# Linear attention and mixture of experts: another order inside the attention iteration, first norms made several at a time, and idle products at the start

**Profiler page.** How to read it: one execution, slowest core, us unless ns; L and a number is a source line. 1 busy time by engine, 2 the same in 40 slices (tenths; PEclk the granted TensorE clock), 3 DMA queues, 4 the chain that set the end, 5 groups by cost and what they waited for, 6 DMA issues and landing times.

```text
span 451.3 us, 8706 instructions
## 1 busy us (share of the span) xinstructions
PE 395.4 (88%) x2294; PEld 284.4 (63%) x2294; DVE 378.1 (84%) x1394; ACT 300.3 (67%) x704; POOL 293.7 (65%) x311
## 2 busy tenths in 40 slices
PE   2788999998999898889989999999999999999830
PEld 1467777777777777455556555777776768655420
DVE  4666999999999988997979888878778788888987
ACT  3567888788777776545767877787768677754310
POOL 4000477777777777777667777777767576766950
PEclk9989999999999999999999999999999999999975
DMA  8990127223222224941386767886887776118975
GB/s 234 310 200 25 49 76 173 74 77 94 78 78 79 70 79 140 318 133 51 93 272 181 201 169 219 270 255 217 274 265 252 264 213 211 42 53 339 384 234 163
DMA packets 61458, 77.94 MB, mean 173 GB/s; under 512 B 8928, under 2 KB 42592, under 8 KB 61408
## 3 DMA queue, kind: packets, MB, share of 16 engines
q1 hardware_dynamic: 52960, 59.92, 44.9%
q0 software_dynamic: 8448, 17.45, 11.3%
HBM read 50.45 MB, written 26.72 MB: 171 GB/s over the span
## 4 chain that ended last, share of the span: by engine, by line
PE 40%; DVE 38%; SPq 8%; issue 8%; DMA 3%; ACT 3%; DVEq 0%; ACTq 0%
PE bank L1136 19%; PE bank L1157 7%; PE bank L1131 6%; DVE acc L640 4%; PE bank L1002 3%; DVE stats L591 3%; DVE a_all L629 2%; DVE r_idx L667 2%; DVE mv L596 2%; DVE stats L584 2%; SPq L319 2%; DMA arena<-wpack 2%; DVE act L790 2%; SPq L320 2%; DVE lin L782 2%
## 5 line engine op out<-in xcount | busy, mean ns | idle before, releaser
L934 POOL DMA_INDIRECT res<-o_sb,ids_of x136 | 135.8, 998 | 52.9 <-issue 39.3
L928 POOL DMA_INDIRECT disp<-ynb_all,slot x96 | 95.5, 995 | 72.5 <-DVE slot L699 45.1
L1136 PE MATMUL bank<-xT,wt 128*128 128x512 f32 x160 | 75.4, 593 | 1.6 <-DMA wt<-wpack 1.6
L1136 PE MATMUL bank<-ynT,shared_w 128*128 128x512 f32 x128 | 59.1, 596 | 0.0
L520 ACT ACTIVATE o_sb<-o_sb,xg_all 128x128 f32<-128x128 f32 x136 | 43.1, 389 | 0.2
L790 DVE SCALAR_TENSOR_TENSOR act<-lin,glu 128x512 f32<-128x512 f32 x50 | 39.6, 792 | 1.6
L1136 PEld LDWEIGHTS bank<-xT,wt 128*128 128x128 f32 x160 | 27.3, 191 | 20.9 <-issue 15.8
L928 POOL DMA_INDIRECT disp<-xg_all,slot x32 | 32.0, 1000 | 9.8 <-issue 9.4
L511 ACT ACTIVATE glu<-gate_act 128x512 f32<-128x512 f32 x50 | 31.3, 626 | 9.4 <-DVE gate_act L772 9.3
L1136 PEld LDWEIGHTS bank<-ynT,shared_w 128*128 128x128 f32 x128 | 22.5, 190 | 19.6 <-issue 19.6
L505 ACT ACTIVATE xT<-bank 128x512 f32<-128x512 f32 x34 | 20.3, 597 | 16.4 <-PE bank L1002 15.9
(11 more groups left out here) (218 smaller groups left out, 998.3 us busy)
## 6 DMA issues: line engine op xcount, KB each, us to landing
wt<-wpack SPq DMA_DIRECT2D x20, 386.0 KB, 3.8
arena<-wpack SPq DMA_DIRECT2D x20, 386.0 KB, 4.1
xg_all<-disp SPq DMA_DIRECT2D x25, 260.0 KB, 4.1
ynb_all<-wpack SPq DMA_DIRECT2D x16, 386.0 KB, 4.1
acc<-in_x SPq DMA_DIRECT2D x16, 256.0 KB, 5.4
arena<-res SPq DMA_DIRECT2D x8, 512.0 KB, 5.8
xg_all<-res SPq DMA_DIRECT2D x8, 512.0 KB, 5.9
out<-acc SPq DMA_DIRECT2D x16, 256.0 KB, 4.0
```

Source lines behind the costliest of these rows:

```text
L928: pool.indirect_dma_start(out=disp, out_offset=bass.IndirectOffsetOnAxis(ap=slot[:, n, k, c:c + 1], axis=0), in_=ynb[b][:, k, c], in_offse ...
L934: pool.indirect_dma_start(out=res, out_offset=bass.IndirectOffsetOnAxis(ap=ids_of[:, j % 16, c:c + 1], axis=0), in_=o_sb[j % NO][:, c], in ...
L1136: pe.matmul(bank[k][:], w[:, k * P:(k + 1) * P], x, start=True, stop=True).then_inc(up_mm, 1)
```

**Timings so far.**

| | us |
|---|---|
| median of three runs | 453.42 |
| profiled execution, its own time | 453.0 |
| profiled execution, its span | 451.3 |
| TensorE (PE) busy | 395.4 (88%) |
| VectorE (DVE) busy | 378.1 (84%) |
| ScalarE (ACT) busy | 300.3 (67%) |
| GpSimd (POOL) busy | 293.7 (65%) |

**Task.**

```python
x = x + attn(layernorm(x))
x = x + ffn(layernorm(x))

def attn(h):                          # per batch, in chunks of 128 tokens
    q = elu(h @ Wq.T + bq) + 1; k = elu(h @ Wk.T + bk) + 1; v = h @ Wv.T + bv
    A = tril(q_i @ k_i.T)             # chunk i
    num = A @ v_i + q_i @ kv_sum; den = A.sum(-1) + q_i @ key_sum + 1e-6
    key_sum += k_i.sum(); kv_sum += k_i.T @ v_i
    return (num / den) @ Wo.T + bo

def ffn(h):
    scores = softmax(h @ gate_w.T); idx = top_k(scores + gate_b, 2)
    a_e = swiglu((h @ w1_e.T + b1_e) * (h @ w3_e.T + b3_e)); y_e = a_e @ w2_e.T + b2_e
    return sum(scores[idx] * y_e over the two experts) + shared(h)   # shared: the same form
```

**Change tried.** Within an iteration the calls are put in another order on TensorE, ScalarE and VectorE: `features` is split into a key part and a query part, the logits of batch i - 3 come in iteration i rather than at the end of the iteration before, and the mask (`diagonal`) stands behind the routing's choice and the residual. First norms are made in rounds by the list `AHEAD`: rounds 2 to 5, in iterations 0 to 3, make those of batches 2 to 12, and rounds 6 to 8 one each; later rounds hold a second norm alone. Scales and shifts have a place for every norm, so that two waits go, and the epsilon goes into the logarithm's bias and a Newton step instead of an instruction of its own. TensorE does 10 products of the identity before the weights of the attention are waited for, and 8 more before the first transposes. The statistics of batch 0 come before VectorE waits for the constants. The first three parts of the first tile table come one iteration later, and its fourth part moves to unit 3. Places and logits of the last three batches move by one product or so behind the loop.

```diff
+AHEAD = [[0], [1], [2, 3, 4], [5, 6, 7], [8, 9, 10], [11, 12], [13], [14], [15]]
...
+        rounds = [[(1, r - 3)] * (r >= 3) + [(0, n) for n in (AHEAD[r] if r < len(AHEAD) else [])] for r in range(NB + 3)]
...
-                act_e.activation(log_ve[:, has], ve[:, has], ACT.Ln).then_inc(log_done, 1)
+                act_e.activation(log_ve[:, 0:len(rounds[r])], mv[:, has, :, 1], ACT.Ln, bias=ln_eps[:]).then_inc(log_done, 1)
...
 # ScalarE
             for i in range(NB):
-                feature(i)
+                feature_k(i)
+                seed_of(i + 1)
+                feature_q(i)
                 if i >= 1:
                     to_state(i - 1)
+                if i >= 3:
+                    route_exp(i - 3)
+                if i + 1 < NB:
+                    norm1(i + 1)
+                to_v1(i)
                 if i >= 2:
                     norm2(i - 2)
-                to_v1(i)
                 if i + 1 < NB:
-                    norm1(i + 1)
+                    to_xnT(i + 1)
+                to_pairs(i)
                 if i >= 2:
                     to_ynT(i - 2)
-                if i + 1 < NB:
-                    to_xnT(i + 1)
-                seed_of(i + 2)
-                to_pairs(i)
-                if i >= 2:
-                    route_exp(i - 2)
-
+            seed_of(NB + 1)
             to_state(NB - 1)
+            route_exp(NB - 3)
...
 # VectorE
             def norm_stats(r, part):
+                for k, (second, n) in enumerate(rounds[r]):
+                    if second == part:
+                        if second:
+                            dve.wait_ge(y_ready, n + 1)
+                        else:
+                            dve.wait_ge(x_loaded[n], 16)
+                        for c in range(CH):
+                            i = dve.bn_stats(stats[:, k, c], acc[:, CH * n + c])
+                        if part == 1 or (r < 3 and k == len(rounds[r]) - 1):
+                            i.then_inc(norm_step, 1)
                 if part == 1:
+                    dve.wait_ge(norm_step, 2 * r + 1)
+                    for k in range(len(rounds[r])):
                         for c in range(CH):
+                            i = dve.bn_aggr(mv[:, norms_of(r).start + k, c], stats[:, k, c])
                     i.then_inc(norm_step, 1)
-                    dve.wait_ge(norm_step, 3 * r + 2)
-                    dve.tensor_scalar(ve[:, has], mv[:, has, :, 1], LN_EPS, None, ALU.add).then_inc(norm_step, 1)
...
+            norm_stats(0, 0)
+            norm_stats(0, 1)
             dve.wait_ge(c_loaded, 32)
...
             for i in range(NB):
+                features_k(i)
+                rsqrt(i + 1)
+                if i >= 3:
+                    route_logits(i - 3)
+                features_q(i)
+                norm_stats(i + 2, 0)
                 if i >= 3:
                     route_choice(i - 3)
-                norm_stats(i + 2, 0)
-                features(i)
+                if i >= 1:
+                    residual(i - 1)
+                diagonal(i)
                 if i >= 3:
                     route_place(i - 3)
-                if i >= 1:
-                    residual(i - 1)
                 norm_stats(i + 2, 1)
-                diagonal(i)
-                rsqrt(i + 2)
-                if i >= 2:
-                    route_logits(i - 2)
-                if i >= NB - HELD + 2:
-                    table(0, [i - (NB - HELD + 2)])
-
+                if i >= NB - HELD + 3:
+                    table(0, [i - (NB - HELD + 3)])
+
+            rsqrt(NB + 1)
+            route_logits(NB - 3)
...
 # TensorE
+            def stay_awake(n):
+                for _ in range(n):
+                    pe.matmul(bank[5][:, 0:P], ident[:], ident[:], start=True, stop=True)
+
+            pe.wait_ge(pool_const, 5)
+            stay_awake(10)
             pe.wait_ge(aw_loaded, 16)
             pe.wait_ge(dve_const, 1)
-            pe.wait_ge(pool_const, 5)
...
+            stay_awake(8)
             turn_xn(0)
             for i in range(NB):
-                project(i)
+                project_kq(i)
                 if i >= 3:
-                    place(i - 3)
+                    logits(i - 3)
+                if i >= 1:
+                    sum_state(i - 1)
+                project_v(i)
                 if i >= 1:
                     numerator(i - 1, 0)
                     numerator(i - 1, 1)
-                if i >= 2:
-                    turn_yn(i - 2)
                 if i + 1 < NB:
                     turn_xn(i + 1)
                 scores(i)
+                if i >= 3:
+                    place(i - 3)
                 if i >= 2:
-                    logits(i - 2)
+                    turn_yn(i - 2)
+            logits(NB - 3)
             sum_state(NB - 1)
```

**Forecast.** VectorE was taken to bound attention iterations, TensorE close behind; after the change TensorE would bound near 9.24 us. Savings of 8.6 + 0.9 + 2 less 1 and 1.5 make 9 us: 444.5 us forecast, range 439.5 to 450, 0.87 faster.

**Effect.** Faster: a run takes 2.8% less time than it did.

The changed kernel takes 440.26 us, the median of four runs (439.47 to 441.65), against 453.34 us before: a ratio of 0.9715, 95% interval 0.969 to 0.974. It is 13.1 us faster. The profiled execution took 439.47 us.

What follows compares the result with a forecast made beforehand.

Steps and rivals of the forecast that it cites:

- VectorE sets the pace before the change: Middle of the attention stage: VectorE, busy 18.10 of 20 us, sets the 10.31 us iteration, with TensorE close behind.
- An iteration of 9.35 us from taking work off VectorE: Iterations 7 to 15: without the epsilon addition and a first norm, an iteration falls from 10.31 to about 9.35 us.
- TensorE bounds near 9.24 us: Iterations 7 to 15: TensorE's busy share, 17.93/20 of 10.31 us, limits an iteration to 9.24 us.
- 8.96 us for VectorE: Iterations 7 to 15: VectorE's 10.31 us less 0.17 epsilon, 0.86 statistics and 0.32 aggregation.
- The mask behind choice and residual as a danger: Attention loop: next key projection waits for the later mask; at 10.6 us an iteration, sixteen end 5 us later, time 458 us.
- the sum: Whole kernel: 8.6 + 0.9 + 2 - 1 - 1.5 = 9 us saved.
- 2 + 0.9 - 1 = 1.9 us: Early iterations: 0 to 2 gain about 2 us, 4 to 6 about 0.3 us each, iteration 3 loses about 1 us.
- 8.6 us for nine iterations: Iterations 7 to 15: going from 10.31 to about 9.35 us each saves about 8.6 us.
- a loss behind the loop: After the attention loop: routing batch 13 later costs some 1.5 us.
- A warmer TensorE at the start: Iterations 0 to 2: with a shorter chain through the keys, a warmer TensorE (granted clock 0.83 there) gains about 2 us.
- The expert stage follows: Expert stage: it follows TensorE and starts and ends earlier by the summed gain, 9 us.
- let GpSimd catch up with its producer: Expert stage: GpSimd's sends start little earlier, but its scatters catch up by 334.60 us; nine output buffers cover the lag.

**Why the prediction was right, and what it attributed wrongly.**

**The main cause.** The new order of the calls, together with the regrouped norms, shortened what one key product waits for after the last: an iteration takes 9.10 us instead of 10.42 us in iterations 7 to 15. Before, the chain of an iteration was VectorE's own program, one call behind the other, with 0.24 us of ScalarE; now only a loop over three engines is left (key product, features, the routing's choice, residual, mask, next key product), 9.08 us long, with TensorE's own program close behind at 8.78 us. With the first norms one batch at a time in the new order the kernel took 443.25 us, so 10.0 of the 13.1 us come without the regrouping; with the regrouping in the old order it took 449.45 us, a gain of only 3.8 us. Both kept the small edits, of which the idle products made no difference that can be told and the others were not tested alone. The order is the larger part, and in the iteration the two help each other: with the small edits kept, the iteration is 9.86 us (order alone) or 10.18 us (regrouping alone), 0.56 and 0.24 us less than before, and with both 1.32 us less. In the total they do not: 10.0 and 3.8 us add to 13.8 us; the small edits count in both, and the regrouping costs time in the first iterations. Which of the moved calls matter most was not tested apart.

**VectorE sets the pace before the change: right.** The chain of waits of the kernel before runs through VectorE's program, and three more products an iteration on TensorE changed its time by a factor of 1.0003 (0.9984 to 1.0022).

**An iteration of 9.35 us from taking work off VectorE: nearly right in size, wrong in its reason.** The prediction subtracted 1.35 us (a first norm and the epsilon) from VectorE's 10.31 us and took the rest for granted. That step failed: in the old order, with just that work gone, VectorE was busy 16.71 instead of 18.10 us in 20 us, and the iteration was still 10.18 us. A second loop of nearly the same length stood behind VectorE's: features, second norm's copy, values' copy and next first norm's copy on ScalarE, then transposes, scores, logits and key product on TensorE. The new order puts the first norm's copy ahead of the other two on ScalarE, and on TensorE the transposes of the second norm and the logits elsewhere; in the two kernels with the new order whose chains are shown, this loop no longer appears. The Trainium skill (Perfetto Trace Analysis, Identifying the Most-Contended Engine) says to optimise first the engine with the highest occupancy; here that picked the right engine, VectorE at 18.10 of 20 us, but relieving it alone paid 0.24 of 1.35 us an iteration.

**TensorE bounds near 9.24 us: too high, and not the bound.** The prediction took TensorE's busy share before the change (17.93 of 20 us) for the length of its program. Three added products, 0.67 us, made the iteration 9.45 us with TensorE never idle, so its program is 8.78 us without them; the 9.08 us of the changed kernel are set by the wait for the mask. That 9.35 us came near 9.08 us is in part luck: the two terms that gave it, 8.96 us for VectorE and 9.24 us for TensorE, are not what the iteration waits for. The same section of the Trainium skill warns that the busy time of TensorE's products is not a good measure of its headroom; the trace agrees in this: 19.87 of 20 us still hid 0.3 us an iteration.

**The mask behind choice and residual as a danger: the mechanism was right, the size too large.** The prediction feared that the next key product's wait for the mask would make a loop of 10.6 us. It is indeed this loop that sets the pace: 9.9 us an iteration with the new order and single norms, and 9.08 us in the changed kernel, where each key product of iterations 8 to 15 starts 0.15 us after the mask's end. It is also why the regrouping pays at all: it takes one norm's statistics, 0.79 us, out of this loop.

**The size.** 9 us were forecast and 13.1 us measured, inside the range, and the error is in two terms. Up to iteration 7 the sum had 2 + 0.9 - 1 = 1.9 us, and 5.4 us were measured: 0.9 us ahead of iteration 0, 4.0 us in iterations 0 to 2 (forecast 2 us), a loss of 0.5 us in iteration 3 (forecast 1 us) and 1.0 us in iterations 4 to 6. Some of this is the profiled execution's own: the kernel before with the added products, whose program is the same up to iteration 7, got there at 83.42 us and not at 84.58 us, since its iteration 1 took 9.43 us and not 10.43 us; by that execution the early gain is 4.2 us. From iteration 7 on the sum had 8.6 us for nine iterations; 10.6 us were measured over the eight up to the start of iteration 15, as before they took 10.42 and not 10.31 us, and now 9.10 and not 9.35 us. The first unit's products start 182.47 - 165.17 = 17.3 us earlier, so nearly nine such iterations gave 11.9 us; at the first tile 14.1 us are left, a loss behind the loop of 3.2 us where 1.5 us were forecast.

**A warmer TensorE at the start: no gain.** Part of the 2 us that were forecast for iterations 0 to 2 was put down to it. Without the idle products the kernel took 440.31 us, the same within the noise. They shorten the first key and query products from 2.07 and 1.91 us to 1.12 and 1.02 us, but then TensorE stands idle for 2.49 us, its granted clock falls to 0.50 (1.2 GHz), and the scores of iteration 0 are slow instead. The early gain comes mostly from the order: iterations 0 to 2 together take 27.4 us in the changed kernel, 27.3 us without the idle products and 30.0 us in the old order with all the other edits, against 31.4 us before (30.3 us in the other execution).

**The expert stage follows: right.** It was to start and end earlier by what the attention stage gains. 14.09 us at the first tile became 13.6 us at the end. The prediction let GpSimd catch up with its producer; it hardly does now, with 0.3 us of waiting over 136 scatters where it had 13.5 us, and nothing is seen to wait for it.

**What to carry to other kernels.**

When an engine's program is the chain, look for the second loop before counting what taking work off it gives: here VectorE's program (10.4 us), a loop of ScalarE's copies and TensorE (10.2 us), the mask's loop with a first norm in it (9.9 us) and without (9.1 us), and TensorE's program (8.8 us) lay close behind one another. A chain view names what ended last. Where two things end within 0.1 us of each other, add a little work to the one and see whether all of it shows in the time, and look whether the next start keeps a fixed distance from the end of the other. In a software pipeline of in-order engines, put first on each engine what the next iteration's chain waits for, and behind it what merely has to be done in this iteration. Work that is moved to earlier iterations is paid there, and counts only net: 6.1 us gained late, 2.5 us paid in the iterations that took it.

**What the runs showed of the hardware.**

The granted clock of a stretch can read 1.00 while products take twice as long. Without the idle products the stretch from 12 to 16 us reads 1.00, and the key and query products in it took 2.07 and 1.91 us; with them the same products took 1.12 and 1.02 us, also at 1.00. The first record of the clock in that trace lies at 16.39 us, so the 1.00 ahead of it is no reading, and the products that start from 18.47 us on are fast. Early in a trace the durations have to be read as well. The Trainium skill (TensorE: Matmul & The Clock Gate, What's actually happening) says that the engine's default state is throttled and activity releases it; the durations agree with that, the clock's row does not show it. The same page (Seeing it yourself) says that the clock's trace events have been observed to be unreliable; here the events that were recorded agree with the durations.

Early idle products did not keep the clock up. After them and the projections of iteration 0 TensorE stood idle for 2.49 us, and read 0.50 (1.2 GHz) from 18 to 20 us. Nor are they the condition for it: the kernel before has none, stood idle for 2.22 us before its transposes at 20.29 us, and reads 0.50 from 22 to 24 us. The changed kernel without them, with 1.33 us of idle time before the same transposes, reads 1.00 from 18 to 24 us. Why the clock fell in two of the three was not tested.
